# Attention's first batch and end, and the routing stage, in another order

## The edit

In block_a the first batch's LayerNorm statistics come before its first convolution tile on VectorE; its u times D goes from VectorE to GpSimd, which waits with its spline taps for the scaled attention; negA comes later; in the last batch the statistics of batch 1 move to before the reciprocal and those that close the stage to before the residual adds, and dt*u is computed and stored in two halves. In block_c VectorE gates two batches before it corrects gk, gates batch 3 earlier, and adds and routes in another order; TensorE transposes batches 2 and 3 of the scan one batch earlier; the load of batch 2 comes before expert 0's weights; ScalarE mixes the copies of hidden tiles with the rows of the batch before and with the exponentials, splits the weights of expert 0 after the first batch's hidden tiles, and makes the first two one-hot tiles before it copies the tile table; the two products that form the shares go from VectorE to GpSimd.

```diff
-                sp.wait_ge(dtu_done, b + 1)
-                sp.dma_start(dtu_d[b], dtu[:, :, :]).then_inc(stored, 16)
+                if b < NB - 1:
+                    sp.wait_ge(dtu_done, b + 1)
+                    sp.dma_start(dtu_d[b], dtu[:, :, :]).then_inc(stored, 16)
+                else:
+                    for h in range(2):
+                        sp.wait_ge(dtu_done, b + h + 1)
+                        sp.dma_start(dtu_d[b][:, HALVES[h], :], dtu[:, HALVES[h], :]).then_inc(stored, 16)
...
             prepare(ACT.Sqrt)
             for b in range(NB):
                 for e in range(KC):
+                    if b == 0 and e == 1:
+                        root(0)
                     if b == 0 and e == 2:
-                        root(0)
-                        prepare(ACT.Silu)
+                        prepare(ACT.Silu, 1)
...
             v.wait_ge(ld_in, 16 * 3)
+            v.wait_ge(ld_first, 16)
+            ln_sums(0)
             for b in range(NB):
                 for e in range(KC):
                     if b == 0 and e == 1:
-                        v.wait_ge(ld_first, 16)
-                        ln_sums(0)
-                    if b == 0 and e == 2:
                         ln_scale(0)
...
-                if b == 0:
-                    v.wait_ge(negA_exp, 1)
-                    v.tensor_scalar(negA[:, :, :], alog[:, :, :], -1.0, None, ALU.mult)
-                    v.wait_ge(u_done, 4)
-                    for k in range(KC):
-                        i = v.tensor_scalar(du[:, k, :], u[:, k, :], Dp[:, k:k + 1], None, ALU.mult)
-                    i.then_inc(du_done, 1)
-                v.wait_ge(att_exp, b * 4 + 4)
-                v.reciprocal(rinv[:, :], rsum[:, :]).then_inc(att_inv, 1)
-                v.wait_ge(att_inv, b + 1)
+                if b == NB - 1:
+                    kept_sums(range(LT, 2 * LT))
                 if b == 0:
                     v.wait_ge(negA_exp, 2)
                     v.tensor_tensor(dpT[32:32 + R, :], raw_dp[32:32 + R, :], dpT[32:32 + R, :], ALU.subtract).then_inc(negA_exp, 1)
                     v.wait_ge(negA_exp, 3)
+                v.wait_ge(att_exp, b * 4 + 4)
+                v.reciprocal(rinv[:, :], rsum[:, :]).then_inc(att_inv, 1)
+                v.wait_ge(att_inv, b + 1)
...
+                if b == 0:
+                    v.tensor_scalar(negA[:, :, :], alog[:, :, :], -1.0, None, ALU.mult)
...
                 else:
-                    kept_sums(range(LT))
+                    kept_sums(range(LT)).then_inc(ln_step, 1)
...
+                if b == NB - 1:
+                    kept_variance()
                 for t in range(LT):
-                    if b == NB - 1 and t == LT - 1:
-                        kept_sums(range(LT, 2 * LT)).then_inc(ln_step, 1)
-                        kept_variance()
                     v.wait_ge(o_ps, b * 4 + t + 1)
...
             def weigh_input(b):
                 g.wait_ge(att_done, b * 4 + 4)
-                g.wait_ge(stored, b * 64)
+                if b:
+                    g.wait_ge(stored, b * 64)
                 for k in range(KC):
                     i = g.tensor_scalar(du[:, k, :], u[:, k, :], Dp[:, k:k + 1], None, ALU.mult)
                 i.then_inc(du_done, 1)
...
             split_weights()
             g.wait_ge(ld_r, 16 * 15)
             g.tensor_copy(select_r[:, :], select[:, :])
+            g.wait_ge(att_done, 4)
             weigh_taps(0)
             split_context(1)
+            weigh_input(0)
...
-                g.tensor_tensor(dtu[:, :, :], dtv[:, :, :], u[:, :, :], ALU.mult).then_inc(dtu_done, 1)
+                for part in HALVES if b == NB - 1 else (slice(0, KC),):
+                    g.tensor_tensor(dtu[:, part, :], dtv[:, part, :], u[:, part, :], ALU.mult).then_inc(dtu_done, 1)
...
             load_y(0)
             sp.dma_start(gk[:, :, :], a["gk"]).then_inc(ld_gk, 16)
             load_y(1)
+            sp.wait_ge(g_done, 1)
+            load_y(2)
             W.load(sp, 0, 0)
             for dst, name in consts:
                 sp.dma_start(dst, a[name]).then_inc(ld_c, 16)
-            sp.wait_ge(g_done, 1)
-            load_y(2)
             sp.wait_ge(g_done, 2)
             sp.wait_ge(joined, 16 * NB)
             load_y(3)
...
-            g.wait_ge(W.gu_hi_done, 1)
-            g.tensor_tensor(W.slot(W.gu_lo, 0), W.slot(W.raw_gu, 0), W.slot(W.gu_hi, 0), ALU.subtract).then_inc(W.gu_split, 1)
-            g.wait_ge(ld_c, 16 * len(consts))
-            g.tensor_copy(share[:, :, NE:NE + 1].bitcast(I32), tok_id[:, :].rearrange("p (t o) -> p t o", o=1)).then_inc(ids_done, 1)
-            g.wait_ge(W.d_hi_done, 1)
-            g.wait_ge(g_done, 3)
-            g.tensor_tensor(W.slot(W.d_lo, 0), W.slot(W.raw_d, 0), W.slot(W.d_hi, 0), ALU.subtract).then_inc(W.d_split, 1)
-            g.wait_ge(yT_ps, 2 * LT)
-            g.tensor_copy(wide_s[:, :, :], each(iota_s[:, :], P, TOPK))
-            g.tensor_copy(wide_t[:, :, :], each(iota_t[:, :], NSTEP, HOT_V)).then_inc(ids_done, 1)
...
+            g.wait_ge(ld_c, 16 * len(consts))
+            g.tensor_copy(share[:, :, NE:NE + 1].bitcast(I32), tok_id[:, :].rearrange("p (t o) -> p t o", o=1)).then_inc(ids_done, 1)
+            g.wait_ge(yT_ps, 2 * LT)
+            g.tensor_copy(wide_s[:, :, :], each(iota_s[:, :], P, TOPK))
+            g.tensor_copy(wide_t[:, :, :], each(iota_t[:, :], NSTEP, HOT_V)).then_inc(ids_done, 1)
+            g.wait_ge(g_done, NB)
+            g.wait_ge(W.gu_hi_done, 1)
+            g.tensor_tensor(W.slot(W.gu_lo, 0), W.slot(W.raw_gu, 0), W.slot(W.gu_hi, 0), ALU.subtract).then_inc(W.gu_split, 1)
+            g.wait_ge(W.d_hi_done, 1)
+            g.tensor_tensor(W.slot(W.d_lo, 0), W.slot(W.raw_d, 0), W.slot(W.d_hi, 0), ALU.subtract).then_inc(W.d_split, 1)
+            for b in range(NB):
+                q = slice(LT * b, LT * b + LT)
+                g.wait_ge(chosen_done, b + 1)
+                g.wait_ge(r_exp, b + 1)
+                step(g.tensor_tensor(share[:, q, 0:NE], chosen[:, q, :], ex[b][:, :, :], ALU.mult))
+                g.wait_ge(tinv_done, b + 1)
+                scale = tinv[:, q].rearrange("p (t o) -> p t o", o=1).broadcast_to([P, LT, NE])
+                g.tensor_tensor(share[:, q, 0:NE], share[:, q, 0:NE], scale, ALU.mult).then_inc(share_done, 1)
...
                 v.tensor_scalar(chosen[:, q, :], rest[:, :, :], 0.0, None, ALU.is_lt).then_inc(chosen_done, 1)
-                step(v.tensor_reduce(tsum[:, :], top[:, :, :], AX, ALU.add))
-                step(v.reciprocal(tinv[:, :], tsum[:, :]))
-                v.wait_ge(chosen_done, b + 1)
-                step(v.tensor_tensor(rest[:, :, :], chosen[:, q, :], ex[b][:, :, :], ALU.mult))
-                v.tensor_tensor(share[:, q, 0:NE], rest[:, :, :], one(tinv), ALU.mult).then_inc(share_done, 1)
+                step(v.tensor_reduce(tsum[:, q], top[:, :, :], AX, ALU.add))
+                v.reciprocal(tinv[:, q], tsum[:, q]).then_inc(tinv_done, 1)
...
             closer()
             closer()
+            gate(0)
+            closer()
+            v.scalar_tensor_tensor(out=shift[:, :], in0=mv[:, :, 0], scalar=-1.0, in1=guess[:, :], op0=ALU.mult, op1=ALU.mult).then_inc(stats, 1)
+            gate(1)
             v.wait_ge(ld_gk, 16)
             v.wait_ge(mean_ps, 1)
             v.scalar_tensor_tensor(out=gk[:, :, :], in0=bank[7][:, 0:NE].rearrange("p (o e) -> p o e", o=1).broadcast_to([P, KC, NE]), scalar=-1.0,
                                    in1=gk[:, :, :], op0=ALU.mult, op1=ALU.add).then_inc(gk_done, 1)
-            gate(0)
-            closer()
-            v.scalar_tensor_tensor(out=shift[:, :], in0=mv[:, :, 0], scalar=-1.0, in1=guess[:, :], op0=ALU.mult, op1=ALU.mult).then_inc(stats, 1)
-            gate(1)
             add(0)
             variance(0)
             add(1)
             gate(2)
             normal(0)
             variance(1)
+            gate(3)
+            normal(1)
             add(2)
             route(0)
-            gate(3)
-            normal(1)
             variance(2)
+            add(3)
             route(1)
-            add(3)
+            variance(3)
             normal(2)
-            variance(3)
             route(2)
             normal(3)
             choose(0)
...
+            def hidden_and_rows(b, before):
                 for t in range(LT):
-                    if b:
-                        act.wait_ge(lg_ps, LT * (b - 1) + t + 1)
-                    act.wait_ge(h_ps, LT * b + t + 1)
-                    act.activation(hT[:, t, :], bank[4 + t % 2][:, :], ACT.Copy).then_inc(h_sb, 1)
+                    one_hidden(b, t)
+                    if t == 0:
+                        act.wait_ge(ln_done, before + 1)
+                    one_row(before, t)
...
             act.wait_ge(stats, 4)
             silu(3)
+            act.wait_ge(m_step, 1)
+            for t in range(LT):
+                one_hidden(0, t)
+            sqrt(0)
             split_gate_up(0)
```

(79 more changed lines are left out.)

## What the kernel has to compute

```python
x = x + L0_xattn(ln(x), ctx)      # energy = q k^T of ctx; x_m = ln(x) @ softmax(energy)
x = x + L0_ffn(ln(x))             # silu(h gate^T) * (h up^T), then down; weights from splines
x = x + L1_xattn(ctx, ln(x))      # u = silu(conv(ctx in_proj)); dt = softplus(...)
                                  # state = state*exp(dt*A) + (dt*u)*B; y = state.C + D*u; y*silu(z)
x = x + L1_ffn(ln(x))             # top-8 of softmax(h gate_kernel), shares normalised over the 8
```

## The kernel as it stood

| | us |
|---|---|
| median of 3 runs (lowest, highest) | 1544.92 (1543.08, 1551.12) |
| the profiled execution, its own time | 1546.47 |
| its span | 1544.7 |
| busy PE / VectorE (DVE) / ScalarE (ACT) / GpSimd (POOL) | 1432.5 / 1138.7 / 908.3 / 1115.6 |
| mean granted TensorE clock, share of full speed | 0.964 |

### Its profile

One profiled execution on the slowest core, in us unless ns is written; L12 is line 12 of the kernel. 1 busy time (PEld: TensorE's weight loads), 2 busy tenths in 40 slices (PEclk: granted clock), 3 DMA queues, 4 the chain that ended last, 5 costly groups with the idle time before them and its releaser, 6 DMA issues. The chain is left out here.

```text
span 1544.7 us, 26697 instructions
## 1 busy us (share of the span) xinstructions
PE 1432.5 (93%) x6597; PEld 1099.5 (71%) x6598; DVE 1138.7 (74%) x1927; ACT 908.3 (59%) x1398; POOL 1115.6 (72%) x698
## 2 busy tenths in 40 slices
PE   6999778999999999999997579999999999998998
PEld 2555456666666666666656468888898888887987
DVE  5888897888888888888786886665666665655654
ACT  5788677666666666666746654444444444444443
POOL 4565387999999999999963155666667776665666
PEclk9899889999999999999997769999999999999999
DMA  8332557889888888989887747989889999988877
GB/s 291 113 125 99 179 122 151 165 193 226 186 190 205 201 189 189 222 196 193 174 160 250 247 83 162 203 198 197 188 195 201 197 207 197 195 191 184 206 150 133
DMA packets 106416, 283.95 MB, mean 184 GB/s; under 512 B 16641, under 2 KB 18850, under 8 KB 95090
## 3 DMA queue, kind: packets, MB, share of 16 engines
q0 software_dynamic: 43520, 155.57, 50.7%
q1 hardware_dynamic: 60322, 123.12, 26.9%
q10 hardware_dynamic: 2512, 4.52, 0.8%
HBM read 152.28 MB, written 135.08 MB: 186 GB/s over the span
## 5 line engine op out<-in xcount | busy, mean ns | idle before, releaser
L1236 POOL TENSOR_TENSOR B_E<-B_dtu,B_BC 128x512 f32<-128x512 f32 (+3 forms) x121 | 309.9, 2673 | 17.4 <-DMA B_BC<-bc_d 17.2
L2172 POOL DMA_INDIRECT out_x<-D_y,D_rows x144 | 237.7, 1650 | 84.9 <-issue 47.6
L969 ACT ACTIVATE bank<-B_dtv,negA 128x512 f32<-128x512 f32 x256 | 173.2, 688 | 157.4 <-DVE B_E L1104 96.5
L1104 DVE TENSOR_TENSOR_SCAN B_E<-bank,B_E 128x512 f32<-128x512 f32 x192 | 229.9, 1211 | 42.1 <-ACT bank L969 36.2
L1242 POOL TENSOR_TENSOR B_E<-B_E,B_BC 128x1536 f32<-128x1536 f32 x64 | 234.2, 3659 | 32.2 <-DVE B_E L1104 25.2
L2137 POOL DMA_INDIRECT D_rows<-rows_d,D_source x144 | 158.0, 1098 | 124.6 <-DMA out_x<-D_y,D_rows 64.4
L886 PE MATMUL bank<-B_Wd,B_inter 128*128 128x512 f32 x512 | 229.2, 601 | 10.0 <-DVE X L1091 6.2
L1998 ACT ACTIVATE D_xT_hi<-bank 128x512 fp32r<-128x512 f32 x147 | 87.7, 597 | 234.1 <-PE bank L1905 233.6
L1916 PE MATMUL bank<-W_gu_hi,D_xT_hi 128*128 x584 | 201.4, 345 | 9.7 <-ACT D_xT_hi L1998 7.7
L2060 DVE TENSOR_TENSOR D_xT_lo<-bank,D_xT_hi 128x512 fp32r<-128x512 f32 x147 | 101.2, 689 | 140.2 <-ACT D_xT_hi L1998 135.8
L1917 PE MATMUL bank<-W_gu_lo,D_xT_hi 128*128 x584 | 198.3, 340 | 0.0
(11 more groups left out here) (360 smaller groups left out, 3337.9 us busy)
## 6 DMA issues: line engine op xcount, KB each, us to landing
y_d<-B_E POOLq DMA_DIRECT2D x64, 1024.0 KB, 10.6
B_BC<-bc_d SPq DMA_DIRECT2D x128, 256.0 KB, 6.3
W_raw_gu<-in_wgu SPq DMA_DIRECT2D x64, 384.0 KB
W_raw_d<-in_wd SPq DMA_DIRECT2D x64, 256.0 KB
X<-in_x SPq DMA_DIRECT2D x4, 1024.0 KB, 9.5
y_d<-A_du SPq DMA_DIRECT2D x4, 1024.0 KB, 3.9
dt_d<-A_dtv SPq DMA_DIRECT2D x4, 1024.0 KB, 4.0
dtu_d<-A_dtu SPq DMA_DIRECT2D x4, 1024.0 KB, 4.5
```

Of the source, the lines that this page charges most:

```text
L969: act.activation(dA[m % 2][:, :], dtv[:, c, :], ACT.Exp, scale=negA[:, c, n:n + 1]).then_inc(dA_done, 1)
L1104: v.tensor_tensor_scan(state, dA[m % 2][:, :], E[:, s % NR, c, :], 0.0, ALU.mult, ALU.add).then_inc(s_done, 1)
L1236: g.tensor_tensor(E[:, s % NR, c:end, :], dtu[:, at:at + end - c, :], spread(BC[op % NBC][:, :], end - c), ALU.mult).then_inc(dbu_done, 1)
L2172: g.indirect_dma_start(a["out"], bass.IndirectOffsetOnAxis(ap=rows[i][:, ROW - 1:ROW].bitcast(U32), axis=0), ysb[:, i, :], None, compute_o ...
```

## Measured

Change in run time: -0.88%.

Beside new runs of the kernel before (median 1549.38 us) the changed kernel takes 1538.33 us: ratio 0.9912, 95% interval 0.9885 to 0.9940, that is 13.6 us less (9.3 to 17.8). One of the seven executions of the changed kernel took 7989.71 us, for a reason that nothing here shows; it is left out of the ratio, and the median of the other six is 1536.65 us. The profiled executions took 1546.47 and 1538.34 us, their spans 1544.7 and 1536.2 us.

What follows compares the result with a forecast made beforehand. Four stages behind barriers, each bound by the engine ending last there, VectorE in attention's first batch. Terms 2 + 3.3 + 1.5 + 10.5 = 17.3 us, less 1.5 given back, led to 1529 us, 8 times in 10 between 1521 and 1539.

Steps and rivals of the forecast that it cites:

- three waits: Routing, VectorE: router's mean 2.35 us (1.5 counted), batch 2's transposes 4.42 and one-hot loop 2.25, both counted whole.
- Statistics first bring the row maxima 2 us earlier: Attention stage, first batch: 2.46 us of VectorE statistics moved ahead bring row maxima about 2 us earlier; 2 us counted.
- Moving u times D from VectorE to GpSimd is worth 3.3 us: Attention, first batch: VectorE weighs u by D until 35.72 us, 3.3 us after the last exponential; GpSimd has slack.
- The end of the attention stage gives 1.5 us: 2.46 us of statistics leave VectorE's tail, but the last store ends nearly as late, even in halves; 1.5 us counted.
- Routing gets 10.5 us shorter: Routing stage: three VectorE waits shortened and share scalings moved to GpSimd, 1.5 + 4.4 + 2.25 + 2.3 = 10.5 us.
- The 2.3 us for the share products: Routing: two scalings of 0.29 us for each of four batches go from VectorE to GpSimd, counted as 2.3 us.
- A stage gives back 1.5 us because expert 0's weights come late: 1.5 us taken off, above all for first expert's weights, requested later and split by ScalarE in the middle of routing.
- The expert stage keeps its length: The expert stage starts earlier by the remaining gain and, being full, keeps its length.
- The other side, 1553 us, if routing grew by 10 us: Late weights stall ScalarE before batch two's logits, GpSimd slows VectorE; routing grows about 10 us, 1553 us; slower 0.03.
- the 6.8 us counted for the attention stage: Attention stage's part of the 17.3 us: 2 for statistics first, 3.3 for u times D, 1.5 at its end.

## Looking back

### Why the prediction was right in time and only partly in its reasons

The changed kernel is faster by 13.6 us (9.3 to 17.8); about 16 us were forecast. Its 1538.33 us lie only 0.7 us inside the forecast range, and in the traces of the two kernels the changed stages gave 10.0 us together where 17.3 were counted, so it was in part luck that the time came out. Main cause: both stages got shorter. In the routing stage the new order took three waits from VectorE (2.35, 4.42 and 2.25 us), and the stage got 3.8 to 5.3 us shorter (97.00 to 97.45 us in three executions of the old one, 92.17 to 93.19 in three of the new); none of the three was taken away alone, so the share of each isn't shown. In the attention stage the first batch's LayerNorm statistics came ahead of its first convolution tile, which shortened it by 1.2 to 6.7 us: the old stage took 176.13 and 180.66 us in two executions, the stage with the statistics first 173.96 to 174.90 in five. With the new attention stage alone the whole time was 6.2 us shorter (0.9 to 11.3), ratio 0.9960; with the new routing stage alone the ratio was 0.9968 (0.9933 to 1.0003), both together 0.9912.

- *Statistics first bring the row maxima 2 us earlier.* They came 3.7 us earlier (27.54 to 23.80 us) and the last exponential 2.1 us (32.37 to 30.28). Right. The first transposes of the normalised x began 2.1 us earlier (22.15 to 20.05); the rest of the 3.7 us is TensorE's clock, since the transposes and energy matmuls behind them ran in part at a granted clock of 0.50 before and at 1.00 after. The exponentials gained only the 2.1 us: they stand back to back in ScalarE's queue and did not wait for the maxima in either kernel. With this move alone the attention stage ended at 174.50 us, as with all of the change (174.85), against 176.13 and 180.66 for the old one: it gave all that the new stage gave, 1.6 or 6.2 us where 2 were counted.
- *Moving u times D from VectorE to GpSimd is worth 3.3 us.* This step failed. With the work back on VectorE the stage ended at 174.54 us, no later than without it, and the reciprocal, counted from the first row maximum, came 0.5 us later. The sum of both terms, 5.3 us, met the 5.25 us by which the reciprocal of the softmax sums moved (35.64 to 30.39), but the second term was no separate gain. Once the maxima are early, the work takes 2.53 us inside a wait, ahead of GpSimd's splits (of the projection weights into a high and a low part). In the kernel before it ran beside them and took 4.03 us; with GpSimd held back until the attention was scaled it took 1.67 us, and that stage ended at 175.91 us. In another execution of the old stage it began 0.6 us ahead of the splits, took 2.59 us, and the stage ended at 176.13 us. So part of the gain on 180.66 us is likely that the new order keeps clear of this collision; how often the old order meets it isn't known from two executions.
- *The end of the attention stage gives 1.5 us.* It gave nothing. From the end of VectorE's product for dt to the next stage it was 9.0 us before (171.67 to 180.66) and 9.5 after (165.37 to 174.85). VectorE had been ready 0.86 us ahead before, and is 1.9 us ahead now; the last store, of dt*u, sets the end, and its second half lands no sooner after GpSimd's product than the whole did (4.7 and 4.4 us).
- *Routing gets 10.5 us shorter.* The stage fell by 4.2 us (97.35 to 93.19). The three waits did go. But GpSimd's subtraction of the weights, put behind the gating of batch 3, now starts with VectorE's 128x4 shift of the LayerNorm and holds it for 3.42 us in place of 0.16. With that subtraction held until the shift was done the stage took 88.54 us, 8.8 us less than before and 3.6 to 4.65 less than in the executions without this wait. 3.26 us of that are the shift's own; beside it TensorE's transposes of the last batch took 1.95 us at a granted clock of 1.00 there and 3.16 to 3.65 us at 0.50 to 0.62 without the wait, and what lowered the clock isn't shown. So the waits taken away were nearly of the size counted, and this placing took about half of it back. The 2.3 us for the share products were no gain: back on VectorE the stage took 92.44 us, inside the 92.17 to 93.19 of the executions without them, since VectorE waits 2.45 us for the last logits and 1.01 us for the ranks.
- *A stage gives back 1.5 us because expert 0's weights come late.* The weights were there when ScalarE came to split them, where ScalarE had waited 2.65 us for them before; nothing stalled on their load. The loss came from where GpSimd's part of that split was put.
- *The expert stage keeps its length.* It took 631.70 us before and 633.78 after, and between 623.70 and 636.02 in eight executions of one code. That the interval's centre lies 5 us beyond the 8.5 us of the two traces is within this spread; it has no other explanation here.
- *The other side, 1553 us, if routing grew by 10 us.* This sum doesn't come out: with the 6.8 us counted for the attention stage kept, 1544.92 + 10 - 6.8 is about 1548. It did not happen: GpSimd's work did slow VectorE, by 3.26 us at the shift, but routing still got shorter.

The Trainium skill, page "SBUF — State Buffer", section "Who interferes with whom", says that a VectorE instruction with two SBUF inputs contends with a GpSimd instruction that reads SBUF, and that the pair of ports which the two share is an exclusive lock. By that rule a tiny operation can wait out a long one, and the trace agrees: the shift took 3.42 us beside a subtraction of 3.44, while the four adds that have one input in PSUM kept 2.47 us beside the second part of the same split.

### What to carry to other kernels

Two savings that end at the same wait are not two separate terms: recount the second with the first in place. When work moves in GpSimd's queue, look at what VectorE does at the new place; there a long two-input operation on GpSimd stopped an operation of 0.16 us for 3.4 us, and one more semaphore wait took that away. Where an untouched stage scatters by more than the change is worth, compare stage lengths.

### What the runs showed of the hardware

GpSimd loses too: its u times D took 10.83 us in the first batch, beside VectorE's work on large tiles, and 6.19 us in the last. TensorE's clock changed as well. Mean shares of the stretch from 22 to 30 us (length, busy time of PE, PEld, DVE, ACT, POOL with counts, granted clock, DMA share, GB/s), the kernel before first, then the changed one:

```profile
22.00:30.00 8.00, 7.18 (x25) 4.52 (x26) 3.37 (x5) 7.97 (x15) 7.30 (x14) 0.79 0.75 289
```

```profile
22.00:30.00 8.00, 7.77 (x24) 3.59 (x23) 4.29 (x7) 7.97 (x17) 7.80 (x15) 1.00 0.80 304
```

Before, TensorE had stood idle for 3.34 us until the normalised x came, and part of this stretch ran at the lower of its two levels (1.2 in place of 2.4 GHz): the second eight transposes took 1.97 us and the energy matmuls 4.41. With the statistics first the idle time was 0.94 us, the clock stayed full up to 30 us, and they took 1.09 and 3.60; from 30 to 36 us, with little work on TensorE, it was 0.89. Another execution of the old order stood idle for 2.67 us and had 0.81 over the same stretch, but there the low part lay in the 16 transposes (3.47 us), and the energy matmuls took 3.60. So both executions with the longer idle time show the lower level behind it, but not in the same matmuls.
